# A graph kernel: attention sums that carry their own denominators, and one stage a layer

### Which function is being tuned?

```python
def _gat_conv(h_in, src, dst, eattr, W, a_src, a_dst, We, a_e, b, n_nodes):
    h = h_in @ W
    alpha = (h @ a_src)[src] + (h @ a_dst)[dst] + eattr @ We @ a_e
    alpha = jax.nn.leaky_relu(alpha, 0.2)
    m = jax.ops.segment_max(alpha, dst, num_segments=n_nodes)
    ea = jnp.exp(alpha - m[dst])
    denom = jax.ops.segment_sum(ea, dst, num_segments=n_nodes)
    coef = ea / denom[dst]
    return jax.ops.segment_sum(h[src] * coef[:, None], dst, num_segments=n_nodes) + b
...
h = relu(_gat_conv(x, ..., W1, ...)); h = relu(_gat_conv(h, ..., W2, ...))
h = _gat_conv(h, ..., W3, ...)          # W3: 80 to 128
x = _layernorm(x + (h + x))             # by node, over 128 features
```

### Which lines change?

Each destination's coefficients are no longer divided by its denominator. The node rows get a column of ones, so that the contraction's result has an 81st row, the denominators, and the next layer's node rows (or, after the third, the last norm) are multiplied by the reciprocal, per node. Biases ride along in the rows' weights: a row of the weight array for layers two and three, an extra matmul by a row of ones for the first. The segment maximum comes from one forward and one backward scan of the same data, with one hop for both; a hop's result is merged by a scalar_tensor_tensor with masks that the setup makes. The self loop's score is made per edge, so only the destination term is scattered and scanned. The four stages of a layer are one, without barriers between them; the ReLU goes by five pieces; the window table's memory holds what picking needs. Zeroing the sums moves from VectorE to GpSimd. The last norm takes 128 nodes as partitions, with bn_stats and bn_aggr, and stores each four tiles when they are done.

```diff
-COEF_UNIT = 32768.0
+COEF_UNIT = 16384.0
...
+            nc.vector.tensor_scalar(not_loop[:], loop_share[:], -1.0, BIG, ALU.add, ALU.mult)
+            nc.vector.tensor_tensor_scan(first_run[:], same[:], same[:], 1.0, ALU.mult, ALU.mult)
+            chain.link(nc.vector.tensor_tensor_scan(pen_last[:, ::-1], same_next[:, ::-1], same_next[:, ::-1], 1.0,
+                                                    ALU.mult, ALU.mult))
+            nc.vector.tensor_scalar(pen_first[:], first_run[:], -1.0, BIG, ALU.add, ALU.mult)
+            chain.link(nc.vector.tensor_scalar(pen_last[:], pen_last[:], -1.0, BIG, ALU.add, ALU.mult))
...
+            lo_rep = flat_bf[:, 0:4 * HALF * P].rearrange("p (k n) -> p k n", k=4)
+            lo_T = flat_bf[:, 4 * HALF * P:6 * HALF * P].rearrange("p (k n) -> p k n", k=2)
+            by_chunk = flat[:, 3 * HALF * P:3 * HALF * P + len(GROUPS) * P].rearrange("p (g e) -> p g e", e=P)
+            picked = score[:, 0:HALF * NT].rearrange("p (c h) -> p c h", c=HALF)
+
...
+                pool.wait_ge(asad_made, 1)
...
+                        out=e_first, out_offset=bass.IndirectOffsetOnAxis(ap=first_pos[:, k:k + 1], axis=0),
+                        in_=asad[:, k, 1:2], in_offset=None).then_inc(scattered, 16)
+                pool.wait_ge(rows_made, 1)
+                nc.gpsimd.memset(acc[0:WIDE + 1, 0, :], 0.0).then_inc(acc_zeroed, 1)
+                pool.wait_ge(scattered, 16 * NT)
...
+                if not from_x:
+                    for c in range(CHUNKS):
+                        own = inp[0:WIDE + 1, c * CHUNKS * P:(c + 1) * CHUNKS * P]
+                        nc.vector.tensor_scalar_max(own, own, 0.0).then_inc(relu_done, 1)
...
+                    rec_four = rec[:, 0:FULL].rearrange("p (b t) -> p b t", t=TILES)
+                    nc.vector.tensor_scalar_max(rec_four, four[:, :, :, WIDE + 2], 0.5)
+                    chain.link(nc.vector.tensor_scalar_max(rec[:, FULL:NT], last_tile[:, WIDE + 2:WIDE + 3], 0.5))
+                    chain.link(nc.vector.reciprocal(rec[:], rec[:]))
+                    nc.vector.tensor_tensor(asad_four, four[:, :, :, WIDE:WIDE + 2],
+                                            rec_four[:, :, :, None].to_broadcast([P, NT // TILES, TILES, 2]), ALU.mult)
+                    chain.link(nc.vector.tensor_tensor(asad[:, FULL, :], last_tile[:, WIDE:WIDE + 2],
+                                                       rec[:, FULL:NT].to_broadcast([P, 2]), ALU.mult))
...
+                dve.wait_ge(as_turned, 1)
+                nc.vector.tensor_copy(by_chunk[:, 0:4, :].rearrange("p g e -> p (g e)"), psum[:, PICK_BANK, 0:4 * P]
+                                      ).then_inc(as_moved, 1)
+                dve.wait_ge(as_turned, 2)
+                nc.vector.tensor_copy(by_chunk[:, 4:MAIN, :].rearrange("p g e -> p (g e)"),
+                                      psum[:, PICK_BANK + 1, 0:(MAIN - 4) * P]).then_inc(as_moved, 1)
+                nc.vector.tensor_copy(by_chunk[0:rest, MAIN, :],
+                                      psum[0:rest, PICK_BANK + 1, (MAIN - 4) * P:(MAIN - 3) * P]).then_inc(as_moved, 1)
+
+                dve.wait_ge(first_landed, 16)
+                nc.vector.tensor_tensor_scan(scan_b[:], same[:], scan_f[:], 0.0, ALU.mult, ALU.add
+                                             ).then_inc(ad_state, 1)
+                dve.wait_ge(ad_row, 1)
+                nc.vector.tensor_tensor_scan(crow_a[0:1, 1:P + 1], link_rows[0:1, 0, :], psum[0:1, HOP_BANK, 0:P],
+                                             0.0, ALU.mult, ALU.add).then_inc(ad_carry, 1)
+                dve.wait_ge(ad_start, 1)
+                chain.link(nc.vector.tensor_copy(starts[:, 0:1], psum[:, HOP_BANK, 3 * P:3 * P + 1]))
+                chain.link(nc.vector.scalar_tensor_tensor(scan_b[:], first_run[:], starts[:, 0:1], scan_b[:],
+                                                          ALU.mult, ALU.add))
+
+                dve.wait_ge(as_landed, 16)
+                chain.link(nc.vector.tensor_tensor(score[:], score[:], scan_b[:], ALU.add))
+                nc.vector.scalar_tensor_tensor(self_s[:], not_loop[:], ae_mean[:, l:l + 1], score[:], ALU.add, ALU.add)
+                chain.link(nc.vector.tensor_tensor(score[:], score[:], ae[l][:], ALU.add))
+                nc.vector.scalar_tensor_tensor(self_s[:], self_s[:], SLOPE, self_s[:], ALU.mult, ALU.max)
+                chain.link(nc.vector.scalar_tensor_tensor(score[:], score[:], SLOPE, score[:], ALU.mult, ALU.max))
+                chain.link(nc.vector.tensor_tensor(as_cl[:], score[:], self_s[:], ALU.max))
+                nc.vector.tensor_tensor_scan(scan_f[:], pen[:], as_cl[:], -BIG, ALU.add, ALU.max)
+                nc.vector.tensor_tensor_scan(scan_b[:, ::-1], pen_next[:, ::-1], as_cl[:, ::-1], -BIG, ALU.add, ALU.max
+                                             ).then_inc(max_state, 1)
+                dve.wait_ge(max_row, 1)
+                nc.vector.tensor_tensor_scan(crow_f[0:1, 1:P + 1], link_rows[0:1, 1, :], psum[0:1, HOP_BANK, P:2 * P],
+                                             -BIG, ALU.add, ALU.max)
+                nc.vector.tensor_tensor_scan(crow_b[0:1, 1:P + 1][:, ::-1], link_rows[0:1, 3, :][:, ::-1],
+                                             psum[0:1, HOP_BANK, 2 * P:3 * P][:, ::-1], -BIG, ALU.add, ALU.max
+                                             ).then_inc(max_carry, 1)
+                dve.wait_ge(max_start, 1)
+                chain.link(nc.vector.tensor_copy(starts[:, 1:3], psum[:, HOP_BANK, 3 * P + 1:3 * P + 3]))
+                nc.vector.scalar_tensor_tensor(scan_f[:], pen_first[:], starts[:, 1:2], scan_f[:], ALU.add, ALU.max)
+                chain.link(nc.vector.scalar_tensor_tensor(scan_b[:], pen_last[:], starts[:, 2:3], scan_b[:],
+                                                          ALU.add, ALU.max))
+                chain.link(nc.vector.tensor_tensor(scan_f[:], scan_f[:], scan_b[:], ALU.max))
+                nc.vector.tensor_tensor(self_s[:], self_s[:], scan_f[:], ALU.subtract).then_inc(lowered, 1)
+                nc.vector.tensor_tensor(score[:], score[:], scan_f[:], ALU.subtract).then_inc(lowered, 1)
+                dve.wait_ge(exped, 1)
+                chain.link(nc.vector.tensor_tensor(self_s[:], self_s[:], loop_share[:], ALU.mult))
+                dve.wait_ge(exped, 2)
+                nc.vector.tensor_tensor(score[:], score[:], self_s[:], ALU.add).then_inc(coef_made, 1)
...
+                    after(nc.vector.tensor_scalar(key[:], key[:], -1.0, None, ALU.add), 4)
+                    for q in range(AHEAD_KEYS):
+                        key_hot_of(q)
+                    after(nc.vector.tensor_scalar(row_i[:], row_f[:], 0.0, float(AW - REG), ALU.max, ALU.min), 5)
+                    dve.wait_ge(coef_turned, 2)
+                    first_half, rest_half = psum[:, COEF_BANK, 0:4 * P], psum[:, COEF_BANK + 1, 0:CH - 4 * P]
+                    after(nc.vector.tensor_scalar(coef[:, 0, 0:4 * P], first_half, COEF_UNIT, None, ALU.mult), 6)
+                    after(nc.vector.scalar_tensor_tensor(coef[:, 1, 0:4 * P], first_half, COEF_UNIT,
+                                                         coef[:, 0, 0:4 * P], ALU.mult, ALU.subtract), 7)
+                    for q in range(AHEAD_KEYS):
+                        coef_of(q)
+                    after(nc.vector.tensor_scalar(coef[:, 0, 4 * P:CH], rest_half, COEF_UNIT, None, ALU.mult), 8)
+                    after(nc.vector.scalar_tensor_tensor(coef[:, 1, 4 * P:CH], rest_half, COEF_UNIT,
+                                                         coef[:, 0, 4 * P:CH], ALU.mult, ALU.subtract), 9)
+                    after(nc.vector.tensor_scalar(place[:], place[:], -float(WIN), None, ALU.add), 10)
+                    after(nc.vector.tensor_scalar(row_f[:], row_f[:], float(WIN), None, ALU.add), 11)
+                    for q in range(QUADS):
...
+                act.wait_ge(asad_made, 1)
+                for k in range(NT):
+                    of = psum[:, k // TILES, k % TILES * cols:k % TILES * cols + WIDE]
+                    if from_x:
+                        last = nc.scalar.copy(nodes[:, k, 0:WIDE], of)
+                    else:
+                        last = nc.scalar.activation(nodes[:, k, 0:WIDE], of, ACT.Copy, scale=rec[:, k:k + 1])
+                last.then_inc(nodes_made, 1)
+                act.wait_ge(scattered, 16 * NT)
+                act.dma_start(scan_f[:], e_first[0:EP, :].rearrange("(p n) one -> p (n one)", p=P)
+                              ).then_inc(first_landed, 16)
+                act.wait_ge(as_moved, 2)
+                act.dma_start(by_rows(e_as, 0, MAIN), by_chunk[:, 0:MAIN, :]).then_inc(as_stored, 16)
+                act.wait_ge(as_moved, 3)
+                act.dma_start(rest_rows(e_as), by_chunk[0:rest, MAIN, :]).then_inc(as_stored, 16)
+                act.wait_ge(as_stored, 32)
```

(211 more changed lines are left out.)

542 lines of the change are left out of this document (192 added, 350 removed).

### What does the profiler show before the change?

The page is one execution under the profiler, slowest core; times in us unless marked ns, Lnnn a source line. Parts: engine busy times, 40 slices in busy tenths (PEclk is TensorE's granted clock), DMA queues, the critical chain, the costliest instruction groups (busy, mean ns, idle before and its releaser), DMA issues. The chain is left out here.

```text
span 2653.4 us, 51604 instructions
## 1 busy us (share of the span) xinstructions
PE 1964.8 (74%) x18499; PEld 1445.2 (54%) x18525; DVE 1945.7 (73%) x6254; ACT 623.1 (23%) x1077; POOL 108.6 (4%) x126
## 2 busy tenths in 40 slices
PE   3777798678484377339999774299998661899995
PEld 1333444333242376238888664178887650688882
DVE  7999411421515668779999588799996786999986
ACT  6444101111301000013333200033332000333331
POOL 1000000000100021000000030000000400000000
PEclk9999999789698555569999855599999555999996
DMA  2333200000000337222222174122221760222220
GB/s 76 112 112 114 87 0 0 0 1 0 0 1 11 111 120 255 88 71 84 84 85 85 44 255 149 47 88 84 84 86 39 215 215 29 86 85 84 84 61 24
DMA packets 111290, 216.25 MB, mean 81 GB/s; under 512 B 16474, under 2 KB 28936, under 8 KB 110216
## 3 DMA queue, kind: packets, MB, share of 16 engines
q1 hardware_dynamic: 105688, 204.65, 23.9%
q10 hardware_dynamic: 3024, 9.27, 1.0%
q0 software_dynamic: 2400, 0.08, 0.1%
HBM read 181.36 MB, written 32.60 MB: 81 GB/s over the span
## 5 line engine op out<-in xcount | busy, mean ns | idle before, releaser
L1002 PE MATMUL psum<-sum_table,nodes 128*80 128x240 f32 x2550 | 594.8, 366 | 0.0
L1019 PE MATMUL psum<-sum_key_hot,sum_lo_coef 128*128 128x200 bf16 x4896 | 537.7, 259 | 56.8 <-DVE sum_lo_coef L915 42.4
L1019 PEld LDWEIGHTS psum<-sum_key_hot,sum_lo_coef 128*128 128x128 f16 x4896 | 475.7, 114 | 134.6 <-DVE sum_key_hot L924 62.0
L987 ACT ACTIVATE sum_table<-psum 128x500 f32<-128x500 f32 x612 | 359.6, 588 | 736.3 <-PE psum L1019 726.6
L924 DVE TENSOR_SCALAR sum_key_hot<-iota_key,sum_key 128x200 bf16<-128x200 bf16 x2448 | 496.1, 264 | 35.2 <-PE psum L1019 34.6
L915 DVE TENSOR_TENSOR sum_lo_coef<-sum_lo_hot,coef 128x512 f16<-128x512 f16 x1224 | 459.8, 416 | 0.0
L1002 PEld LDWEIGHTS psum<-sum_table,nodes 128*80 128x80 f32 x2550 | 351.7, 150 | 83.5
L1454 PE MATMUL psum<-as_parts,lo_hot 128*128 128x25 bf16 x7344 | 231.5, 183 | 103.7 <-DVE lo_hot L1416 103.5
L1454 PEld LDWEIGHTS psum<-as_parts,lo_hot 128*128 128x128 bf16 x7344 | 211.9, 104 | 123.7 <-issue 123.7
L423 PE MATMUL psum<-adj,parts 128*128 128x512 bf16 (+1 forms) x1199 | 242.6, 357 | 1.9 <-issue 0.7
L397 PE MATMUL psum<-adj_key_hot,adj_lo_hot 128*128 128x200 bf16 x816 | 183.6, 373 | 70.0 <-DVE adj_key_hot L306 70.0
(11 more groups left out here) (279 smaller groups left out, 1402.9 us busy)
## 6 DMA issues: line engine op xcount, KB each, us to landing
lo_rep<-e_lo SPq DMA_DIRECT2D x204, 384.0 KB
sum_lo_hot<-d_lo SPq DMA_DIRECT2D x306, 256.0 KB, 2.6
d_lo<-adj_lo_hot SPq DMA_DIRECT2D x102, 256.0 KB, 2.0
attr<-in_attr ACTq DMA_DIRECT2D x6, 1088.0 KB, 5.0
efirst<-e_first SPq DMA_DIRECT2D x3, 816.0 KB, 5.3
xT<-in_xT ACTq DMA_DIRECT2D x1, 1562.5 KB
temp<-in_x SPq DMA_DIRECT2D x6, 256.0 KB, 4.5
out<-nodes SPq DMA_DIRECT2D x1, 1536.0 KB
```

Source lines behind the costliest of these rows:

```text
L987: nc.scalar.activation(table[:, b % 2, :, q % BATCH, :], psum[:, q % SUM_BANKS, 0:NT * REG].rearrange("p (h w) -> p h w", w=REG), ACT.Copy ...
L1002: last = nc.tensor.matmul(psum[0:WIDE, OUT_BANK + b % 2, 0:BATCH * REG], lhsT=nodes[:, h, 0:WIDE], rhs=table[:, b % 2, h].rearrange("p j w ...
L1019: last = nc.tensor.matmul(to[:, :, at:at + WIN], lhsT=lo_coef[:, q % COEF_RING, part, :, k], rhs=key_hot[:, q % SUM_KEY_RING, k].rearrange ...
```

### What were the times without the change?

| what | us |
|---|---|
| median of 3 runs | 2654.28 (2651.9 to 2656.49) |
| profiled execution | 2655.06, span 2653.4 |
| TensorE busy | 1964.8 (74%) |
| VectorE busy | 1945.7 (73%) |
| contraction matmuls, L1002, 2550 of them | 594.8, 366 ns each |
| weight loads of L1002, 80 columns, 2550 of them | 351.7, 150 ns each |
| table matmuls, L1019, 4896 of them | 537.7, 259 ns each |

### What happened to the run time?

Faster: a run takes 4.3% less time than it did.

The changed kernel takes 2539.45 us (2536.55 to 2540.79, four runs) where the kernel before took 2654.82 in runs beside it: a ratio of 0.9566, with a 95% interval of 0.9553 to 0.958, or 115 us less. The forecast was 2519, with a range of 2490 to 2548.

What follows compares the result with a forecast made beforehand. The prediction took the serial VectorE chain of each layer's soft stage, with TensorE waiting, as lying on the path. Gains 138 + 5 + 9 less costs 11 + 6 gave 135 us, so 2519 us, 8 in 10 between 2490 and 2548.

Steps and rivals of the forecast that it cites:

- The main cause: Soft stage between picking and sums, a serial VectorE chain while TensorE waits: 46 us saved a layer, 138 in all.
- the new chain: Soft stage after the change, counted from its parts: an estimated 38 us a layer, where 84 us lay on the path.
- the trip through memory: Part of the new soft-stage chain in which the coefficients travel through memory while the sums' keys are made: 5 us.
- Layer starts: First row matmul to first one-hot: barriers and whole ReLU ahead go, about 2.5 us in each of two layers, 5 in all.
- The new masks: Setup: the masks add about 6 us.
- The bias products: First layer's start: 25 bias matmuls at 0.44 us a tile cost 10 to 11 us.
- The last stage's gain: First matmul to last store, 48 us before: 9 us less, with 25 small denominator products and stores along the way.
- The way to slower: Contractions: 81st column spoils the load shape of 2550 products, 191 us more, kernel about 2710 us; slower given 0.03.

### Why the prediction came out 20 us low but within its range

**The main cause was right.** The kernel got faster because the serial chain on VectorE between picking and sums, in which TensorE had little to do, shrank from 84 to 39 us in each of three layers: 133.9 us in the traces, where 138 were forecast. The forecast counted the new chain from its parts, and in the second layer each part came within 1.2 us of it (the farthest, the trip through memory, 6.2 where 5 was counted). Taking only the denominators out of the kernel before, with all its stages and barriers kept, brought 2657.7 down to 2591.1 us and the third layer's chain from 83.8 to 62.9. Of a layer's 45 us the denominators are thus 20.9. By durations in the traces of the second layer, the joined end of the stage gives 10.5 (14.8 to 4.3 from the coefficients' transposes to the first matmul of the sums), the self loop's own prefix 6.2, the stage's start 4.2 (zeroing moved off VectorE, 3.6 with the waits around it, and a barrier; the wider copies gave nothing), the maximum by one hop 2.6, and the trip through memory 0.9. Of the 10.5, preparing the keys during the trip is 6: with that alone put back behind the coefficients the kernel took 2557.3 us, and the three chains 45.0, 44.8 and 45.6 us. The other 4.5 and the parts after it are read from durations; no run took them away one by one.

**Layer starts and setup were close.** Starting the row products with the first fifth of the ReLU, without a stage between, gave 4.2 us in two layers (5 forecast). The new masks took 5.2 us of VectorE in the setup (6 forecast). The first row product came 4.4 us later: 1.4 of the 5.2 came back as setup loads were in earlier, and 0.6 is the first bias product.

**The bias products were mis-sized.** The forecast priced 25 products of one row at 0.44 us each, 11 us, as for the row products. The first layer's start grew by 19.2: one bias product and one row product by turns took 1.30 us a tile. With all bias products made first, and the same sums, each took 0.44 us again, the pair of sets 21.9 us, and the kernel 2529.6 us. The price was that of the change from a product that sums over one row to one that sums over 128, and back.

**Picking was taken as unchanged, and it lost 14.0 us.** This is the step that failed: the forecast moved the zeroing off VectorE and put nothing for it where it went. GpSimd zeroes the sums there for 2.9 us, and a one-hot of VectorE that starts beside it takes 2.8 or 3.2 us instead of 0.6: 7.4 us over three layers. A further 2.5 are longer waits for the broadcast loads (9.6 against 7.1 us, the first wait of each layer left out). The remaining 4.1 lie nearly all in the second layer, where about half of the steps take 1.62 to 1.73 us from one to the next instead of 1.51; no run here shows the cause. Moving the zeroing beside the scores made the one-hots short again, and held up nothing there, yet the kernel took 2539.9 us: 4.8 us came back as waits for the loads. What the zeroing costs is therefore not its 7.4 us; most of that is waited out anyway. Moving it off VectorE still paid, as it took some 3.6 us a layer out of the chain.

The Trainium skill, in "SBUF — State Buffer", section "SBUF: two separate sides", calls the port pair that VectorE and GpSimd share an exclusive lock, held for a whole instruction, which a VectorE operation needs in a 2-port mode, or with two SBUF inputs against a GpSimd operation that reads SBUF. These traces agree: the bf16 one-hot waited out the zeroing, the score operations with two inputs and float32 results kept their 1.0 to 1.07 us beside it, and zeroing reads nothing. In which mode the one-hot ran, no row shows.

**The last stage's gain was sized too small.** Forecast were 9 us from its first product to its last store, from about 1.1 us of VectorE a tile; from the first scaled tile to the last store it took 22.5 us for 25 tiles, 0.9 each, and first product to last store fell by 11.2 us. The time behind the last store, which the forecast left out, fell by another 4.5; together with the stage's start it is 15.5.

**The way to slower didn't come.** Contractions with 81 result rows instead of 80 kept their 366 ns, their loads went from 150 to 151, and the sums took 335 us a layer before and after.

Together: 133.9 + 4.2 + 15.5 gained, 19.2 + 14.0 + 4.4 lost, 116 us in the profiled executions. The some 20 us between forecast and result are the 8 us on the bias products, the 14 on picking and 4 on the chain, less 6.5 on the last stage and small change.

### What carries over to other kernels?

Where one engine runs a serial chain while the others wait, count its operations and price them by the rows: here those of the denominators, taken out alone, showed in full with every barrier kept. Normalising after a sum, with the denominator as one more row of it, cost the products nothing here, at 81 rows instead of 80; what it adds lies elsewhere, as in the 10.8 us of small denominator products in the last stage. An operation that moves to an idle engine is not free: look at what runs beside it, and before giving it another place, look at which wait comes next.

### What did the runs show of the hardware?

- Float32 products that sum over 1 and over 128 rows, by turns, took 0.65 us each; in two sets of their own, 0.44. Products over 81 and 128 rows by turns, in the last stage of the changed kernel (L1602 and L1604), start 0.42 to 0.43 us apart at the same granted clock of 0.50, each with a weight load of its own, so it isn't turns as such:

```profile
2507.51 0.55 PEld L1604 LDWEIGHTS psum<-twice,xT 128*128 128x128 f32 x2
...
2507.93 0.55 PEld L1602 LDWEIGHTS psum<-w_last,gat_acc 81*128 81x128 f32 x2
...
2508.36 0.55 PEld L1604 LDWEIGHTS psum<-twice,xT 128*128 128x128 f32 x2
```

  The Trainium skill, in "TensorEngine Tiling (Array Packing)", section "Key Properties", says that a change of tiling mode drains TensorE. A product of one row may use another such mode than one of 81 or 128; the numbers fit that, but no run here shows the mode.
- A GpSimd zeroing of 2.9 us stopped a bf16 one-hot of VectorE for most of its length, and did not slow the three operations with two inputs and float32 results that ran beside it (1.01, 1.07 and 1.00 us, with it and without).
- During picking, some 37 to 45 us after a layer's first one-hot, the broadcast loads fell behind in the kernel before as well as in the changed ones, by 0.7 to 4.5 us in each layer. Just ahead of that, about when the scatter's last packets go, single load packets of the changed ones take up to 2.2 to 7.5 us, where 0.12 is the median; the cause stays open.
